# Expert weights as the stationary operand for routed pairs, routed pairs first, three classes of lists

### Which function is being tuned?

```python
x = hidden                                   # (4, 1024, 128)
a = x + global_latent_attn(rmsnorm(x))       # 16 heads of 8, 4 key/value heads, causal
a = a + local_gqa_attn(rmsnorm(a))           # the same heads, window of 32
x = layernorm(x + a)
shared = (silu(x @ sg.T) * (x @ su.T)) @ sd.T            # inner size 256
p = sigmoid(x @ router.T + bias)                         # 8 experts, the best 2 of each token
y_e = (silu(x @ wg[e].T) * (x @ wu[e].T)) @ wd[e].T      # inner size 256
out = layernorm(x + shared + sum over the best 2 of p_e / sum(p) * y_e)
```

### What does the change do?

For a routed pair the rows were the stationary operand and an expert's 512 gate and up columns the moving one; the hidden values came out by token, were transposed by TensorE and copied by ScalarE. Now ScalarE copies both experts' gate and up weights to a fixed tile, these are stationary, and the hidden values come out already transposed. The transposes, their copy and `ps_h` go, and `ps_y` has two buffers; the down matmul follows its gates by one step instead of two. The routed pairs come first and the shared pairs stand mostly between pair 19 and pair 20; the last share is dispatched after 13 pairs are sent instead of 9. The lists of the routing have three classes instead of two, so that chunks 4 and 5 are loaded once 28 pairs are sent, and only 6 and 7 wait for all 36. The rows of the first eight pairs are loaded at the end of the attention, and the last block has no GpSimd drain.

```diff
-LISTS = tuple(EXPERTS * (2 if part else 1) for part in range(SHARES))
+LISTS = tuple(EXPERTS * (part + 1) for part in range(SHARES))
...
-EARLY_PAIRS = -(-EARLY_POSITIONS // 2)
+SENT_PAIRS = (-(-EARLY_POSITIONS // 2), -(-LATER_POSITIONS // 2), PAIRS)
...
-SHARED_FIRST = [8, 9, 10, 11]
-SEQUENCE = ([("shared", j) for j in SHARED_FIRST] + [("routed", m) for m in range(PAIRS)] + [("shared", j) for j in SHARED_LAST])
+SHARED_AFTER = {4: 20, 5: 28, 8: 20, 9: 20, 10: 20, 11: 20, 12: 20, 13: 19, 14: 36, 15: 36}
...
-FINAL_SENDS = 9
+FINAL_SENDS = 13
...
-LAST = 2
+LAST = 1
+AHEAD = 2
...
-        block = ctx.enter_context(nc.Block())
+        block = ctx.enter_context(nc.Block(no_gpsimd_drain=True))
...
+            sp.wait_ge(p_dve[0], picked(0, "row"))
+            sp.wait_ge(st["dispatched"][0], 16 * 2 * SHARE_TILES[0])
+            for m in range(RING):
...
+                for t in range(2):
+                    sp.dma_start(st["rows"][:, m, t, :], st["x_rows"][bass.ds(first_rows[2 * (m % GROUP) + t], P), :]
+                                 ).then_inc(st["rows_loaded"][m], 16)
...
-            def move_hidden(n):
-                act.wait_ge(h_turned, SEQUENCE[n][1] + 1)
-                after(act, downs, n - 1)
-                act.activation(hidden_t[n % 2][:], ps_h[:], ACT.Copy).then_inc(h_moved, 1)
+            def copy_weights(m):
...
+                if m >= 2:
+                    act.wait_ge(gates, ROUTED_AT[m - 2] + 1)
+                for t, e in enumerate(weights_at[m]):
+                    act.activation(expert_weights[m % 2][:, t, :], weights[:, bass.ds(e, 2 * FF)], ACT.Copy
+                                   ).then_inc(weights_copied, 1)
...
-                if kind == "routed":
-                    for t, e in enumerate(weights_at[m]):
-                        last = pe.matmul(ps_gu[n % 2][:, t, :], rows_t[m % 2][:, t, :], weights[:, bass.ds(e, 2 * FF)],
-                                         start=True, stop=True)
...
+                for f in range(2 * FF // P):
+                    to = ps_gu[n % 2][:, f // 2, f % 2 * 2 * P:(f % 2 + 1) * 2 * P]
+                    if kind == "routed":
+                        for t in range(2):
+                            last = pe.matmul(to[:, t * P:(t + 1) * P], expert_weights[m % 2][:, t, f * P:(f + 1) * P],
+                                             rows_t[m % 2][:, t, :], start=True, stop=True)
+                    else:
+                        last = pe.matmul(to, weights[:, f * P:(f + 1) * P], tokens_t[:, 2 * m:2 * m + 2, :], start=True, stop=True)
...
-            def turn_hidden(n):
-                pe.wait_ge(hiddens, n + 1)
-                after(pe, h_moved, SEQUENCE[n][1])
-                for t in range(2):
-                    for f in range(2):
-                        last = pe.transpose(ps_h[:, f, t, :], hidden[n % 2][:, t, f * P:(f + 1) * P], ident[:])
-                last.then_inc(h_turned, 1)
```

More of the change, by code:

```diff
@@ L276, in choose @@
             step("second_from", dve.tensor_tensor, taken[:, EXPERTS:2 * EXPERTS], taken[:, 0:EXPERTS], fresh, ALU.add)
-            step("rest", dve.tensor_tensor, ends[0][:, ENDS + EXPERTS:ENDS + 2 * EXPERTS], v["avail"][:],
-                 taken[:, EXPERTS:2 * EXPERTS], ALU.subtract)
+    if stage == "left":
+        last_list = part * EXPERTS
+        if part:
+            if part == FINAL:
+                second = ends[0][:, ENDS + EXPERTS:ENDS + 2 * EXPERTS]
+                step("later_left", dve.tensor_tensor, v["early_left"][:], v["later"][:], v["avail"][:], ALU.min)
+                step("later_more", dve.tensor_tensor, v["early_left"][:], v["early_left"][:], taken[:, EXPERTS:2 * EXPERTS],
+                     ALU.subtract)
+                step("later_first", dve.tensor_scalar, second, v["early_left"][:], 0.0, None, ALU.max)
+                step("third_from", dve.tensor_tensor, taken[:, last_list:last_list + EXPERTS], taken[:, EXPERTS:2 * EXPERTS],
+                     second, ALU.add)
+            step("rest", dve.tensor_tensor, ends[0][:, ENDS + last_list:ENDS + last_list + EXPERTS], v["avail"][:],
+                 taken[:, last_list:last_list + EXPERTS], ALU.subtract)
+            if whole:
+                step("later_over", dve.tensor_tensor, v["over"][:, :, 0:begun], every, st["multiples"][:, :, 0:begun], ALU.is_gt)
+                step("later", dve.tensor_reduce, v["later"][:], v["over"][:, :, 0:begun], AX.X, ALU.add)
     if stage == "ends":
@@ L1424 @@
+SEQUENCE = [step for m in range(PAIRS + 1) for step in [("shared", j) for j, after in SHARED_AFTER.items() if after == m]
+            + [("routed", m)] * (m < PAIRS)]
 ROUTED_AT = {m: n for n, (kind, m) in enumerate(SEQUENCE) if kind == "routed"}
 SHARED_AT = {j: n for n, (kind, j) in enumerate(SEQUENCE) if kind == "shared"}
-MARKED_AT = {ROUTED_AT[m] + 2: m // GROUP for m in range(0, PAIRS, GROUP)}
-LATE_BEGIN = 0
-LATE_MOMENTS = 2
+EARLY_MARKS = {0: -1, 4: 3, 8: 7}
+MARKED_AT = {EARLY_MARKS.get(m, ROUTED_AT[m] + 1): m // GROUP for m in range(0, PAIRS, GROUP)}
@@ L1429 @@
+LATE_WORK = {0: ['sum', 'stats0'], 1: ['stats1', 'stats2', 'stats3', 'stats4'], 2: ['stats5', 'stats6', 'stats7', 'moments0', 'moments1', 'moments2'], 3: ['moments3', 'moments4', 'moments5', 'moments6', 'moments7', 'var_eps']}
 LATE_SHIFT = 4
-LATE_TOKENS = {5: (0, 2), 6: (2, 5), 7: (5, 8)}
-LATE_TURNS = (8, 9)
-LOGITS_AT = 10
+LATE_TOKENS = {5: (0, 3), 6: (3, 6), 7: (6, 8)}
+LATE_TURNS = (7, 8)
+LOGITS_AT = 9
 LATE_EXP_AT = 10
-FINAL_SENDS = 9
-PICK_AT = {1: {'blocks': 5, 'ends': 7, 'starts': 7, 'past': 7, 'rows': 8, 'experts': 8}, 2: {'prob': 10, 'first': 10, 'second': 11, 'third': 11, 'weights': 11, 'totals': 12, 'scan': 12, 'slots': 12, 'slot1': 13, 'slot2': 13, 'blocks': 14, 'ends': 14, 'starts': 16, 'past': 19, 'rows': 20, 'experts': 20}}
@@ L1442 @@
-END_STEPS = {f: 6 if f in FILLED else 2 for f in END_AT}
-POWER_BEFORE = {END_AT[f] - SHARED_AT[SHARED_FIRST[-1]] - LAST: f for f in FILLED}
-FINALS_AFTER = PAIRS - 1
+FINAL_SENDS = 13
+POWER_AT = 2
+PICK_AT = {1: {'blocks': 6, 'left': 6, 'ends': 7, 'starts': 8, 'past': 8, 'leaps': 8, 'rows': 8, 'experts': 9}, 2: {'prob': 10, 'first': 11, 'second': 12, 'third': 12, 'weights': 13, 'totals': 14, 'scan': 14, 'slots': 14, 'slot1': 14, 'slot2': 14, 'blocks': 15, 'left': 16, 'ends': 17, 'starts': 20, 'past': 21, 'leaps': 22, 'rows': 22, 'experts': 23}}
@@ L1445 @@
+TURN_AT = {c: SHARED_AT[c * CT // 2] - 3 for c in range(LATE) if c not in FILLED} | {
+    c: LATE_TURNS[c - LATE] for c in range(LATE, CHUNKS)}
+GATHERED_AT = {0: 35, 1: 36, 3: 38, 2: 39, 4: 41, 5: 43, 6: 46, 7: 48}
+LAST = 1
+AHEAD = 2
+END_AT = {0: (36, 36), 1: (37, 37), 3: (39, 40), 2: (40, 41), 4: (42, 42), 5: (44, 44), 6: (47, 47), 7: (49, 49)}
+SHIFT_AT = {0: 39, 1: 40, 3: 43, 2: 43, 4: 45, 5: 46, 6: 49, 7: 50}
+POWER_BEFORE = {0: 28, 1: 30, 3: 32, 2: 33}
 RESULTS = 4
@@ L1474, in expert_phase @@
         acc = sb("acc", [P, TILES, D])
-        rows = sb("rows", [P, RING, 2, ROW])
+        rows, rows_loaded = st["rows"], st["rows_loaded"]
         rows_t = [sb(f"rows_t{p}", [P, 2, P]) for p in range(2)]
-        gated = [sb(f"gated{p}", [P, 2, FF]) for p in range(2)]
-        hidden = [sb(f"hidden{p}", [P, 2, FF]) for p in range(2)]
+        gated = [sb(f"gated{p}", [P, 2 * FF]) for p in range(2)]
+        expert_weights = [sb(f"expert_weights{p}", [P, 2, 2 * FF]) for p in range(2)]
         hidden_t = [sb(f"hidden_t{p}", [P, 2, 2, P]) for p in range(2)]
@@ L1491, in expert_phase @@
         ps_gu = [ps(f"ps_gu{p}", [P, 2, 2 * FF]) for p in range(2)]
-        ps_h = ps("ps_h", [P, 2, 2, P])
-        ps_y = ps("ps_y", [P, 2, D])
+        ps_y = [ps(f"ps_y{p}", [P, 2, D]) for p in range(2)]
         ps_x = ps("ps_x", [P, CT, P])
@@ L1519, in part_of, with sent_of @@
             return sum(m >= end for end in SHARE_PAIRS)
-        def half_of(m):
-            return int(m >= EARLY_PAIRS)
+        def sent_of(m):
+            return sum(m >= end for end in SENT_PAIRS)
         def chunk(c):
@@ L1528, in routed @@
             return SEQUENCE[n][0] == "routed"
-        def routed_before(n):
-            return sum(kind == "routed" for kind, _ in SEQUENCE[:max(n, 0)])
         def gate(n):
-            return ps_gu[n % 2][:, :, 0:FF] if routed(n) else ps_gu[n % 2][:, 0].rearrange("p (t f) -> p t f", f=FF)
+            return ps_gu[n % 2][:, 0]
         def up(n):
[L1538 to L1547, removed]
+            return ps_gu[n % 2][:, 1]
         def turned_at(step):
@@ L1567, in _ @@
             row_at = [sp.alloc_register(f"row{k}") for k in range(2 * GROUP)]
-            for m in range(PAIRS):
+            for m in range(RING, PAIRS):
                 if m % GROUP == 0:
@@ L1579, in _ @@
                                  ).then_inc(rows_loaded[m % RING], 16)
-                if m == FINALS_AFTER:
-                    load_chosen(0)
-            load_chosen(1)
+            for part in range(SHARES):
+                load_chosen(part)
             for p in range(RESULTS):
```

(116 more changed lines are left out.)

68 lines of the change are left out of this document (29 added, 39 removed).

### What does the profiler show before the change?

The page is one execution under the profiler, slowest core; times in us unless marked ns, Lnnn a source line. Parts: engine busy times, 40 slices in busy tenths (PEclk is TensorE's granted clock), DMA queues, the critical chain, the costliest instruction groups (busy, mean ns, idle before and its releaser), DMA issues. The chain is left out here.

```text
span 679.4 us, 16696 instructions
## 1 busy us (share of the span) xinstructions
PE 581.2 (86%) x6178; PEld 306.1 (45%) x6178; DVE 478.2 (70%) x1268; ACT 425.8 (63%) x597; POOL 377.6 (56%) x427
## 2 busy tenths in 40 slices
PE   2587998999998989899999987999779999999940
PEld 1233333234443334344243433457666777666830
DVE  3657687768996498977678895588646775336773
ACT  3476888788777976677986666646425544444433
POOL 2558555755444554433433877634872567777822
PEclk9999999899999999999999988999979999999985
DMA  9434204960000000000000011100041321445152
GB/s 248 170 129 160 98 1 129 306 210 5 1 8 2 1 19 4 18 6 17 17 2 6 20 47 34 46 10 5 18 123 42 84 76 53 126 110 175 55 186 62
DMA packets 56574, 48.03 MB, mean 71 GB/s; under 512 B 27392, under 2 KB 53664, under 8 KB 55840
## 3 DMA queue, kind: packets, MB, share of 16 engines
q1 hardware_dynamic: 45408, 35.63, 18.4%
q0 software_dynamic: 4352, 9.05, 3.9%
q10 hardware_dynamic: 6736, 2.30, 1.3%
HBM read 35.29 MB, written 28.98 MB: 95 GB/s over the span
## 5 line engine op out<-in xcount | busy, mean ns | idle before, releaser
L945 ACT ACTIVATE prob<-ps_s 128x1024 f32<-128x1024 f32 x320 | 308.6, 1024 | 86.7 <-PE ps_s L1316 63.2
L1364 PE MATMUL ps_v<-prob,va 128*32 128x512 f32 x1152 | 154.5, 615 | 5.8 <-POOL prob L833 5.8
L1316 PE MATMUL ps_s<-qs,ks 32*128 32x512 f16 x576 | 99.6, 391 | 24.5 <-ACT prob L945 16.8
L1607 POOL DMA_INDIRECT y_rows<-y,to_row x72 | 70.8, 983 | 39.5 <-DVE y L1728 21.6
L1316 PEld LDWEIGHTS ps_s<-qs,ks 32*128 32x128 f16 x576 | 24.5, 91 | 135.2 <-ACT prob L945 95.5
L833 POOL TENSOR_SCALAR_AFFINE_SELECT prob<-prob 128x1024 f32<-128x1024 f32 x64 | 68.8, 1095 | 21.2 <-ACT prob L945 21.0
L1640 ACT ACTIVATE gated<-ps_gu 128x512 f32<-128x512 f32 x46 | 27.5, 598 | 78.8 <-PE ps_gu L1835 62.4
L1835 PE MATMUL ps_gu<-weights,rows_t 128*128 x144 | 68.1, 595 | 0.0
L765 POOL COPY pairs<-pairs 128x128 f16<-128x128 f16 (+2 forms) x36 | 10.6, 324 | 75.6 <-DVE pairs L1071 75.5
L1721 DVE TENSOR_TENSOR hidden<-ps_gu,gated 128x512 f32<-128x512 f32 x36 | 24.8, 690 | 37.8 <-PE ps_h L1848 31.7
L868 POOL DMA_INDIRECT x_rows<-marked,index x39 | 43.3, 1111 | 10.6 <-issue 9.7
(11 more groups left out here) (235 smaller groups left out, 1072.1 us busy)
## 6 DMA issues: line engine op xcount, KB each, us to landing
x_rows<-in_blank SPq DMA_DIRECT2D x8, 2112.0 KB, 13.0
rows<-x_rows SPq DMA_DIRECT2D x72, 66.0 KB, 2.0
chosen_y<-y_rows SPq DMA_DIRECT2D x8, 512.0 KB, 5.2
weights<-in_weights SPq DMA_DIRECT2D x1, 3456.0 KB, 13.1
vd<-v_rows SPq DMA_DIRECT2D x128, 4.0 KB
out<-result ACTq DMA_DIRECT2D x8, 256.0 KB, 2.2
marked<-in_hidden SPq DMA_DIRECT2D x3, 512.0 KB, 5.7
r_in<-in_hidden SPq DMA_DIRECT2D x6, 256.0 KB, 2.9
```

The costliest lines, as they stand in the source:

```text
L945: act.activation(probs_at(n, 0, SLOT_COLS), scores_at(n, 0, SLOT_COLS), ACT.Exp, scale=HD ** -0.5 / GAIN ** 2).then_inc(exped, 1)
L1316: last = pe.matmul(scores_at(n, j * BANK, BANK).rearrange("p (r q) -> p r q", r=REP), ks[b % QUERY_BATCHES][rows, kt * P:(kt + 1) * P], qs ...
L1364: last = pe.matmul(bank[g * VW:(g + 1) * VW, :, :], va[b % VALUE_BATCHES][:, kt, g, :], probs_at(n + g // 2, g % 2 * BANK, BANK).rearrange ...
L1607: pool.indirect_dma_start(y_rows, bass.IndirectOffsetOnAxis(ap=to_row[:, m, t:t + 1], axis=0), y[m][:, t, :], None).then_inc(y_sent[half_o ...
```

### How fast was the old version?

| what | us |
|---|---|
| median of three runs | 684.27 |
| profiled execution | 681.41 |
| its span | 679.4 |
| TensorE, 525 to 549 us: busy | 24.00 of 24.00 |
| TensorE, 580 to 624 us: busy | 43.88 of 44.00 |
| first GpSimd instruction of the expert phase | starts at 499.32 |
| `gated` (silu) on ScalarE, 128x512 | 0.598 each |
| `hidden_t` (copy) on ScalarE, 128x512 | 0.603 each |
| `rows_t` (copy) on ScalarE, 128x256 | 0.378 each |
| gate times up on VectorE, 128x512 | 0.690 each |

### Faster or slower?

New time over old: 0.9759, so faster.

The changed kernel takes 666.54 us median (665.72 to 667.53, four runs) against 685.04 us over four runs of the kernel before. One of these four, 762.76 us, was a slow run, and the ratio, 0.9759 with a 95% interval of 0.9728 to 0.9789, goes by fast runs alone: 2.4% faster. The span of the profiled execution is 664.7 us against 679.4.

The account below looks back on a forecast made before the run. The prediction took GpSimd's sends to set the end: last send 15.5 us sooner, plus 7.8 us saved behind it by two fewer chunks, so 684.3 - 23.3 = 661 us, range 651 to 673.

Parts of the forecast that it names:

- The pair itself: Routed pair on TensorE: transposes (0.44 us) go, eight gate matmuls take 1.78 us for some 1.72; about 2.85 us for 3.27.
- The end is set by GpSimd's sends: Expert phase: about 131 us of GpSimd work from 499.3 us, most idling gone; last send at 632 us against 647.67.
- the wait for the last share: GpSimd in the expert phase: the shared pairs were claimed to hide this wait; no size of its own was given.
- the 2.1 us a pair of silu, rows and weights: ScalarE per routed pair: two 128x512 copies for one, about 0.6 us each; in all some 2.2 us, claimed to fit.
- Behind the last send: End of the kernel: two last chunks instead of four, following each other every 3.9 us, save 7.8 us.
- The strongest way to the other side: Down matmul waits for silu and product, pair stays at 3.27 us; only shorter tail remains, about 676 us; chance 0.12.

### Why the forecast held in its range and missed in two of its steps

The forecast was 661 us, 651 to 673; measured were 666.54 us. The main cause of the gain is TensorE's shorter pair (a pair is one step on two blocks of rows, and y its result, which GpSimd sends): with 0.45 us of work a pair put back on TensorE, and nothing else altered, the expert phase became 11.2 us longer, out of the 15.0 us that it had become shorter, and the kernel took 677.88 us. That is slightly more than the change had taken, as a pair then needs 3.34 us, against 3.27 before the change and 2.90 behind it; scaled to the 0.37 us between these two the loss would be 9.2 us, an estimate. Next come the order of the pairs (7.0 us when undone), the third class of lists, which lets chunks 4 and 5 be finished ahead of the last send (6.5 us), and the missing GpSimd drain (3.8 us).

By place the gain looks otherwise: the last send of y came only 3.0 us sooner, and 12.0 us were gained behind it. The shorter pair and the order are what kept the last send from coming later: without the one it came 156.5 us after GpSimd's first instruction of the phase, without the other 152.4, against 148.35 before the change and 145.36 with both.

- *The pair itself.* Forecast: 2.85 us for 3.27 (its own terms, 0.44 us less for the transposes and 0.06 more for the gates, make 2.89), the eight small gate matmuls 1.78 us. Measured: 2.90 and 1.79 us where nothing waits. The sixteen weight loads behind them, 196 ns each in the profile of the changed kernel, are hidden: the first starts at 599.83 us, while the matmuls of the pair ahead run until 600.11. The Trainium skill, "TensorE: Matmul & The Clock Gate", section "Step-by-step: what each phase is for", says that TensorE pulls weight loads ahead of matmuls in flight; the trace agrees, since 16 loads of 196 ns would make 3.1 us one after the other, and the whole group takes 1.79.
- *"The end is set by GpSimd's sends."* This is the step that failed. GpSimd's work (131 us) was put end to end, with about 1 us left of the 21.6 us that it had idled for y. The wait for y only halved, to 10.7 us, and other waits for VectorE grew: in all 20.3 us, against 23.7. So the last send came 3.0 us sooner, not 15.5. GpSimd waits for y, y comes at TensorE's pace, and the put-back work on TensorE moved the last send by 11.1 us. The shared pairs, which the forecast used to hide the wait for the last share, take TensorE's time too: eight instead of four now stand ahead of the last routed pair, 2.62 us each, so that its gates start 2.3 us later than before the change (134.2 and 131.9 us after GpSimd's first instruction), although every pair is shorter. The sends do matter: with the old order, and nine pairs sent ahead of the dispatch of the last share (its rows' way to the blocks) instead of thirteen, the last send came 7.1 us later, and behind the dispatch GpSimd hardly waited for y. Two loads share the limit, and the forecast let one of them run free.
- *Where the waits came from.* Ahead of the dispatch GpSimd idled 0.86 + 0.38 + 2.30 + 2.88 + 0.78 + 2.97 = 10.2 us for VectorE, where it had idled 22.4. The last 2.97 us are for the index of the last share: it was made by 554.92 us, when it had been made by 550.41 and GpSimd had come to it only at 555.64. Its routing is tied to step 14 of the phase, and fourteen routed pairs now stand ahead of it, where it was step 13 behind four shared and nine routed pairs; with 0.45 us put back on each pair the index came another 5.5 us later. Pairs 0 to 18 took 3.20 us each on average (502.08 to 559.71 for 18), not 2.90, though eleven of these 18 distances are 2.7 to 3.0 us. The first pair took 3.84 us, at a granted clock of 0.50 from 502 to 506 us (1.2 of 2.4 GHz), after TensorE had stood idle for 3.18 us ahead of 500.12 and 0.82 us ahead of 501.62. TensorE itself does the late router's matmuls (1.69 us at 533.82). And from 520 to 527 us the chain of waits runs over ScalarE: the 2.1 us a pair of silu, rows and weights, which were said to fit, stand there beside up to 1.25 us of late tokens (the last share's, normalized there), and two pairs took 3.82 and 3.48 us. Behind the dispatch four pairs fewer were left to send, 10.1 us, of which one more power (GpSimd's part of a chunk's normalization, 1.2 us) and new waits (1.34 + 4.50 + 0.99 + 0.88 + 0.53 = 8.2 us) took most.
- *The end of the phase.* VectorE was busy 30.07 of 33 us from 613 us on, with chunks standing between the products of the last pairs, and TensorE idled 5.07 us there. Taking 3.1 us of adds out of that work gained only 2.2 us by the trace, and nothing by the medians, because the sends then follow one another without a gap. VectorE kept the program's order: its add at 613.38 us idled 1.38 us for the chunk's load, and the next pair's product, whose silu was done at 613.85, came behind both adds at 614.71. The Trainium skill, "TensorE: Matmul & The Clock Gate", section "Architectural detail: the array is 16× 32×32, not 1× 128×128", calls the queues of ScalarE and VectorE strict FIFO; these three times agree with it, but no run here holds a ready instruction behind one that still waits. Loading the chunks 3.3 us sooner gained only 0.5 us, since the pairs ahead of that add come no sooner.
- *Behind the last send.* Forecast were 7.8 us less for two chunks fewer; measured were 12.0. The two chunks were sized rightly: with chunks 4 and 5 put back there it took 7.95 us more. The rest is the GpSimd drain at the end of the last block, which the change leaves out and the forecast did not count: put back alone, it made the stretch 4.05 us longer and the kernel 671.29 us.
- *The strongest way to the other side* was that a pair stays at 3.27 us because the down matmul, one step behind its gate, waits while ScalarE copies weights and VectorE routes. It came true for single pairs only: for the two at 523 and 527 us, and near the end, where the down matmuls at 620.06 and 637.22 us waited 0.84 and 1.42 us for the product from VectorE, which was adding and normalizing chunks. The pairs 20 to 27 took 2.90 us.

The two misses, 12.5 us too much ahead of the last send and 4.2 us too little behind it, have opposite signs, which is why the sum held in its range. That is luck in part: with the first miss alone the forecast's terms make 673.5 us, just outside of it. The parts undone one by one make 11.2 + 7.0 + 6.5 + 3.8 = 28.5 us, 13.5 more than the phase gained: they overlap, or the new form has costs that no run undid (weights copied by ScalarE, one step less between gate and down, longer lists). How these share it was not tried apart. The put-back matmuls also stand in for the transposes only in TensorE's time, not in their waits for VectorE and ScalarE. And no run has the pairs' new form with fewer shared pairs ahead of the last routed pair but thirteen pairs ahead of the dispatch, so whether a better order lies between the two is open.

### What carries over to other kernels?

Two engines in a loop that feed each other both set its pace: an engine's idle time that is put down to another is not free to be taken until the other's pace, at its slowest steps, is worked out too. Price a shortened step where its engine carries other work as well (here pairs took 3.20 us on average beside the last share's routing and 2.90 without). Work that is moved to hide one wait stands ahead of everything behind it and has to be priced there too (here eight shared pairs ahead of the last routed pair instead of four). Count what stands behind the last transfer, chunks and the end of the program alike, since nothing hides it.

### What was not expected of the hardware?

- The GpSimd drain at the end of the last block costs 3.8 to 4.05 us here, although the last of the 97 indirect DMAs of the phase had been issued 23.75 us ahead of the end.
- Eight traces reached the expert phase at 498.35 to 503.73 us, and seven of them (all but the kernel before, at 499.32) have the same attention code. The four that came before 500 us have a mean granted clock of 0.966 to 0.971 over the whole execution, the four that came behind 502 us 0.959 to 0.964; whether the clock is the cause was not tried. The spread, 5.4 us, is larger than several of the effects above, which is why they are read from a common instruction of the traces. The kernel with the shorter adds shows the limit of that: the one trace has an expert phase 2.2 us shorter, and the median of four runs shows nothing of it (666.60 and 666.54 us).
